# Graph network: the PReLU between attention passes, split between ScalarE and VectorE

**Profiler page.** How to read it: one execution, slowest core, us unless ns; L and a number is a source line. 1 busy time by engine, 2 the same in 40 slices (tenths; PEclk the granted TensorE clock), 3 DMA queues, 4 the chain that set the end, 5 groups by cost and what they waited for, 6 DMA issues and landing times. The chain is left out here.

```text
span 9765.7 us, 195397 instructions
## 1 busy us (share of the span) xinstructions
PE 7270.0 (74%) x49446; PEld 5283.6 (54%) x49446; DVE 5583.8 (57%) x18545; ACT 2870.0 (29%) x12171; POOL 4390.3 (45%) x4759
## 2 busy tenths in 40 slices
PE   8967777777777776777777777776777777777777
PEld 6755555555555554555555555555555555555555
DVE  6565555555555565555555555556555555555556
ACT  3233333333333342333333333333222222222222
POOL 2234444444444444444444444444444444444444
PEclk9977777777777776777777777777777777777777
DMA  5532222222222222222222222222222222222222
GB/s 140 159 86 63 63 62 63 62 62 63 63 62 63 63 71 64 63 62 62 63 62 62 62 64 62 63 62 75 63 63 62 62 63 62 62 63 62 62 63 57
DMA packets 732685, 662.54 MB, mean 68 GB/s; under 512 B 420492, under 2 KB 557902, under 8 KB 732622
## 3 DMA queue, kind: packets, MB, share of 16 engines
q1 hardware_dynamic: 554218, 314.87, 12.2%
q0 software_dynamic: 149312, 293.96, 11.8%
q10 hardware_dynamic: 29092, 52.97, 1.8%
HBM read 639.39 MB, written 21.78 MB: 68 GB/s over the span
## 5 line engine op out<-in xcount | busy, mean ns | idle before, releaser
L2121 POOL DMA_INDIRECT Gall<-KV,sdn x4440 | 4224.9, 952 | 4824.5 <-DMA sdn<-in_sdn 1906.8
L1397 ACT ACTIVATE vals<-vj,vals 128x32 f32<-128x32 f32 (+1 forms) x7960 | 1794.5, 312 | 19.3
L1390 ACT ACTIVATE vals<-dd 128x16 f32<-128x16 f32 (+1 forms) x606 | 131.6, 217 | 5393.7 <-DVE al L1135 3715.2
L1257 PE MATMUL pE<-bd,ea 64*128 64x128 f32 x4848 | 975.4, 442 | 853.5 <-issue 814.9
L1331 PE MATMUL pG<-KVH,ohB 128*128 128x512 f32 (+1 forms) x2574 | 1469.7, 571 | 91.1 <-DVE cont L1064 90.8
L1130 DVE TENSOR_TENSOR kj<-kj,pQ 128x512 f32<-128x512 f32 x603 | 414.3, 687 | 1858.2 <-remote 1494.1
L1331 PE MATMUL pG<-KVH,ohA 128*128 128x512 f32 (+1 forms) x2574 | 1387.1, 539 | 0.9 <-DVE fm L1152 0.6
L1257 PEld LDWEIGHTS pE<-bd,ea 64*128 64x128 f32 x4848 | 752.4, 301 | 1146.9 <-issue 1142.9
L1331 PE MATMUL pG<-KVL,ohB 128*128 128x512 f32 (+1 forms) x2574 | 1298.6, 505 | 1.2 <-issue 1.2
L1331 PE MATMUL pG<-KVL,ohA 128*128 128x512 f32 (+1 forms) x2574 | 1214.0, 475 | 0.0
L1309 PE MATMUL pY<-fw,Ob 128*42 128x6 bf16 (+1 forms) x4800 | 429.4, 169 | 1041.3 <-issue 1035.1
(11 more groups left out here) (280 smaller groups left out, 8911.6 us busy)
## 6 DMA issues: line engine op xcount, KB each, us to landing
db<-D SPq DMA_DIRECT2D x606, 256.0 KB, 3.7
ea<-in_ea SPq DMA_DIRECT2D x606, 128.0 KB
Gall<-KV,sdn POOLq DMA_INDIRECT x4440
db<-D ACTq DMA_DIRECT2D x202, 256.0 KB, 3.6
qw<-QT SPq DMA_DIRECT2D x1818, 5.2 KB
dr<-in_dr SPq DMA_DIRECT2D x1212, 4.0 KB
ea<-in_ea SPq DMA_DIRECT2D x202, 64.0 KB, 3.5
sdn<-in_sdn SPq DMA_DIRECT2D x606, 12.0 KB, 1.7
```

The source lines that it names most:

```text
L1257: p = e.matmul(pEall[:, c:c + 128], ea[u][64 * x:64 * x + 64, 128 * half:128 * half + 128], bd32[64 * x:64 * x + 64, l, 128 * x:128 * x + ...
L1390: return e.activation(vals[u][:, :, 64:64 + H], dd[:, :, 0:H], ACT.Exp, scale=scale)
L1397: i = e.activation(vals[u][:, j, C * h:C * h + C], vj[u][:, j, C * h:C * h + C], ACT.Identity, scale=vals[u][:, j, 64 + h:65 + h])
L2121: e.indirect_dma_start(G[u][:, j, :], None, kvtab, bass.IndirectOffsetOnAxis(ap=sdn[u][:, j:j + 1], axis=0)).then_inc(s_g[u], 16)
```

**Old kernel.**

- time, median of 3 runs: 9770.37 us (9767.22 to 9771.95)
- the profiled execution's time: 9767.33 us
- its span: 9765.7 us
- PE busy: 7270.0 us (74%)
- DVE busy: 5583.8 us (57%)
- POOL busy: 4390.3 us (45%)
- ACT busy: 2870.0 us (29%)
- mean granted clock of TensorE: 0.74

**Computes.**

```python
h = jnp.maximum(_layernorm(x), 0.0)
x = x + mean_conv(h, edge_attr_16)                 # relu(mean of messages + x @ Wres + bres)
h = jnp.maximum(_layernorm(x), 0.0)
h = transformer_conv(h, ..., H=2); h = jnp.where(h >= 0, h, prelu_a * h)
h = transformer_conv(h, ..., H=2); h = jnp.where(h >= 0, h, prelu_a * h)
h = transformer_conv(h, ..., H=1)
x = x + h
# transformer_conv: softmax over the edges of a target node,
# out = sum(a * (v[src] + e)) + h @ Ws + bs
```

**Patch.** Before, VectorE made `skip = min(val, 0) * a` and then `val = max(val, 0) + skip`. Now ScalarE makes `SQ = relu(-val)`, and VectorE makes `val = SQ * (1 - a) + val`, in its list after the next chunk's fold. The factor `1 - a` is made once, into a new tile `prc`.

```diff
+    prc = sb("prc", [128, 1])
...
-        fold_V = ["den", "rcp", "avg", "val"] + {"mid": ["neg", "act"]}.get(kind, ["xr"])
-        end_V = fold_V[-1]
+        fold_V = ["den", "rcp", "avg", "val"] + {"mid": []}.get(kind, ["xr"])
+        end_V = "act" if kind == "mid" else fold_V[-1]
...
+            if kind == "mid":
+                oV += [("act", c) for c in co]
+                oA += [("neg", c) for c in fo]
...
             for n, (fo, co, ta) in enumerate(rounds):
+                if kind == "mid":
+                    for c in fo:
+                        negative_A(e, c)
                 if tables:
                     for c in co:
                         columns_A(e, c)
...
                 if folds:
                     for c in fo:
                         fold_V_ops(e, c)
+                if kind == "mid":
+                    for c in co:
+                        act_V(e, c)
...
-            else:
-                e.tensor_scalar(skip, val, 0.0, pra[:, 0:1], ALU.min, ALU.mult).then_inc(own["V"], 1)
-                e.wait_ge(own["V"], pV["neg", c])
-                e.scalar_tensor_tensor(val, val, 0.0, skip, ALU.max, ALU.add).then_inc(own["V"], 1)
+
+        def act_V(e, c):
+            e.wait_ge(own["A"], pA["neg", c])
+            e.scalar_tensor_tensor(WK[:, cells(c), :], SQ[:, cells(c), :], prc[:, 0:1], WK[:, cells(c), :],
+                                   ALU.mult, ALU.add).then_inc(own["V"], 1)
+
+        def negative_A(e, c):
+            e.wait_ge(own["V"], pV["val", c])
+            e.activation(SQ[:, cells(c), :], WK[:, cells(c), :], ACT.Relu, scale=-1.0).then_inc(own["A"], 1)
...
+        e.wait_ge(s_w, W_LAYER + 16)
+        e.tensor_scalar(prc[:, :], pra[:, :], -1.0, 1.0, ALU.mult, ALU.add).then_inc(bfp_V, 1)
```

More of the change, by code:

```diff
@@ L849, in fold_V_ops @@
             e.tensor_tensor(val, val, skip, ALU.add).then_inc(own["V"], 1)
-            e.wait_ge(own["V"], pV["val", c])
+            if kind != "mid":
+                e.wait_ge(own["V"], pV["val", c])
             if kind == "mean":
@@ L2209, in _ @@
             e.memset(Mb[:, :], BIG).then_inc(Mb_V, 1)
-            att_pass[l]["V"](e, [before[l]["done"]["G"], before[l]["done"]["V"], before[l]["done"]["A"], (Mb_V, l + 1), (bfp_V, 1)])
+            att_pass[l]["V"](e, [before[l]["done"]["G"], before[l]["done"]["V"], before[l]["done"]["A"], (Mb_V, l + 1), (bfp_V, 2)])
             e.memset(df[:, :], 0.0).then_inc(fold_V, 1)
```

**After the run.** New time over old: 1.0050, so close to no change.

The changed kernel takes 9817.53 us (median of 8 runs, 9808.03 to 9829.07), the kernel before, measured again beside it, 9768.79 us (8 runs, 9765.09 to 9774.44): 48.7 us more, a ratio of 1.0050 with a 95% interval of 1.0039 to 1.0061. It is slower by 0.5%.

A forecast was written before the change was run, and what follows sets the result against it. VectorE was taken to pace the two mid phases, then ScalarE: 9 rounds x 0.28 = 2.5 us saved, less some 1.0 us for filling and draining, about 1.5 us a phase, 3 us for both; 9767.5 us predicted, range 9760 to 9774 us.

The forecast's parts named there:

- The step that failed: Mid phases: the slower of VectorE and ScalarE sets the new round, near 1.8 us, 0.28 us shorter.
- 1.69 us on VectorE: VectorE's mid-phase round of 2.08 us without the 0.39 us negative half.
- 1.78 us on ScalarE: ScalarE's mid-phase round: 1.36 us busy before plus 0.42 us for the added relu.
- near 1.8 us: Predicted length of a mid-phase round after the change, against 2.08 us before, in 9 rounds of each phase.
- The price of the delay: Mid phases: results one chunk later cost some 1.0 us a phase for filling and draining.
- Two terms: Mid phases: the relu's price of 0.42 us on ScalarE, and VectorE's round of 1.69 us.
- The way named to a longer time: Mid phases: in-order queues interlock, each round grows about 0.3 us, 8 us more in all; slower by over 0.2%: chance 0.03.
- The second half: Part of the interlock case: the transposes wait for the late result; the whole case adds about 0.3 us a round.
- 9778 us: Kernel time in the interlock case: 26 rounds x 0.3 = 8 us more, still under 0.2%.
- The first half: Part of the interlock case: the relu waits behind the eviction before it on ScalarE; whole case about 0.3 us a round.

**Why the prediction was wrong.**

The change made the kernel 48.7 us slower (9768.79 to 9817.53 us), where 2.9 us less was forecast and at most 9774 us allowed for. The main cause is the delay by one chunk together with TensorE's order of work. TensorE's list has, in each round, the fold of chunk n (the transpose of its sums into PSUM, on which VectorE starts), the transpose of chunk n-1's result and the products of chunk n-2. Once the result of chunk n-1 comes after the fold work of chunk n, the transpose waits for it, and the next fold, which VectorE needs to go on, stands behind that transpose. VectorE and TensorE then take turns: 1.77 us for VectorE (from 3613.72 to the transpose's start at 3615.49), 1.62 us for TensorE until VectorE starts again at 3617.11, a round of 3.39 us instead of 2.08. After two waits of 1.81 us TensorE's clock was granted at half (0.50); its leg grew to 2.87 us, and the round to 4.65 us. Further kernels were run in a second series, in which the kernel before took 9693.33 us. With TensorE's next fold put ahead of the transpose, and all else of the change kept, the loss was gone: 9688.52 us. With the delay alone, without the relu on ScalarE, it was there in full: 9747.14 us.

The step that failed: the new round was taken as the larger of two sums of work, 1.69 us on VectorE and 1.78 us on ScalarE, hence "near 1.8 us"; it measured 4.65 us, the sum of VectorE's and TensorE's legs. The larger of the two sums holds only if no engine's order ties the two ends of the pipeline together. The price of the delay was put at 1.0 us a phase for filling and draining, as if a chunk that comes later were late only once; through TensorE's order it was late in every round. The sum has no term for TensorE. The trace of the kernel before shows its order (fold, transpose, products) and that it waited 0.50 us for VectorE before each transpose:

```profile
3625.90 0.44 PE L650 MATMUL pY<-ident,WK 128*128 128x128 f32 x2 [0.50 <-DVE WK L858]
```

That wait is the place where a later result stops the next fold too.

Two terms held. The relu was priced at 0.42 us by the copy of the same size and took 0.42. The 1.69 us for VectorE's round is what the rounds came to on average once the fold was put ahead: 1.63 and 1.75 us, alternating. ScalarE's 1.78 us did not hold: with its operations close behind each other they overlapped in part (an eviction of 0.60 us started 0.50 us before the next operation), and in four rounds of that kernel, 6.77 us, ScalarE was busy 6.33 us, or 1.58 us a round. TensorE was busy 6.31 us and VectorE 6.28 us there, so the three were nearly level, and ScalarE was not shown to bound the round.

The way named to a longer time was an interlock of the in-order queues: the relu waits behind ScalarE's eviction, and the transposes wait for the late result. The second half names the wait that did occur, though not the fold that stands behind it, and puts it at 0.3 us a round where 2.57 us were measured; even its 9778 us lay above the stated range. The first half did not happen: ScalarE idled 1.20 us before the relu and waited for VectorE there. With the relu kept and the delay taken away the kernel took 9695.16 us, level with 9693.33 for the kernel before. Nor was the clock in the sum at all: before, the granted clock in this stretch was 1.00, and the prediction has no word of a change. With filler products put into TensorE's waits, which kept the clock at 1.00, the kernel took 9722.09 us and the two phases 91.7 us, against 114.3 us with the change and 63.7 us before: so the halved clock cost some 22.6 of the 50.6 us.

The Trainium skill, in "PSUM — Partial Sum Buffer", section "Engine vs sequencer instructions", says that matmuls "start and complete in program order" and that the queues of the other engines are strict FIFO. The trace agrees: the fold at 3616.66 came after the transpose that waited 1.81 us, though the one result that the fold itself waits for, VectorE's read of the same PSUM bank two chunks before, had ended at 3611.19.

**What to carry to other kernels.**

Before a result is moved to a later place in one engine's list, write down what stands behind its consumer in the consumer's list, and follow whether the producer needs any of that for its next round: if it does, the round is the sum of the legs and not their maximum. Moving the producer's input ahead of the waiting consumer cuts such a loop at no cost in work (here 4.65 to 1.69 us a round on average). And where a change makes TensorE wait longer in every round, as here 1.81 us instead of 0.50, price its legs at half clock too.

**What the runs showed of the hardware.**

Adding useless matrix products to the changed kernel made it faster: with 1.08 us of filler in each round TensorE kept the clock of 1.00, idled 0.89 instead of 1.81 us, and a round fell from 4.65 to 3.39 us; without it the clock stood at 0.50 in the later rounds. Against the kernel before, each in its own series, the ratio is 1.0029 with the filler and 1.0050 without. The Trainium skill, in "TensorE: Matmul & The Clock Gate", Part 1, describes a clock gate that follows how busy the engine has been and knows two states, 1.2 and 2.4 GHz; the 0.50 and 1.00 of these rounds agree with it.

The same kernel before took 9768.79 us in one series (8 runs, 9765.09 to 9774.44) and 9693.33 us in another (24 runs, 9683.09 to 9700.46), 0.8% apart, which is more than the whole effect studied here; only ratios to runs of the same series say anything about it. Whether it is the chip that makes the difference is not shown.
